# Four-layer conditional residual stack: q's loads, the late sequences' scaling and the small weights' place in the queue, and the last dense product in three fp32r terms

### What is the reference?

```python
x = x + einsum('bsi,boi->bso', x, L0_weight[adapter])            # layer 0: one 512x512 weight per sequence
x = x + L1(x)                                                     # layer 1: attention on a paged cache
x = x + einsum('bct,bcd->bdt', x, L2_weights[subject])            # layer 2: a 32x32 weight per sequence
x = x + L3(x)                                                     # layer 3: dense + gated low rank

# L1: 32 query heads, 8 key heads, 128 wide, 512 cached keys + 32 new ones
q, k, v = x @ Wq.T, x @ Wk.T, x @ Wv.T;  q, k = rope(rmsnorm(q)), rope(rmsnorm(k))
scores = q @ concat(k_cache[block_table], k) * SCALE, masked by the sequence's length
o = softmax(scores) @ concat(v_cache[block_table], v);  return o @ Wo.T
# L3
base = einsum('btd,od->bto', x, W);  logits = x @ Wr.T + language bias
gates = softmax of the two largest logits;  h = einsum('btd,erd->bter', x, A)
return base + 2 * einsum('bter,bte,eor->bto', h, gates, B)
```

### What does the change do?

- q's load for sequence b+2, instead of b+1, stands in the turn of sequence b, behind the split of sequence b's q; sequence 3's load goes ahead of the loop.
- The totals of each sequence are inverted in the loop, in place of one reciprocal near the end, and it is the inverses that are turned.
- In the last two sequences GpSimd scales only the 512 cached columns of a pair, and the new columns' copy carries the scale. Of the eight half divisions of heads 0 to 3 in between, head 0's two stay, later; heads 1 to 3 are divided behind.
- The loads of heads 16 to 31 are issued ahead of the 32 small weights of layer 2.
- The last dense product takes high and low parts of W3 and of x: three fp32r products for one fp32 product. ScalarE makes the high parts, VectorE W3's low part, GpSimd that of x.

```diff
             for b in range(2, K_KEPT):
                 load_new_k(b, b)
                 load_pages(b, b)
+                if b == 2:
+                    sp.wait_ge(s_qlo, 4)
+                    load_q(3, 1)
...
                     store_o(b - 2, c)
-                    if not isinstance(t, int) or b + 1 < NB:
-                        sp.wait_ge(s_qlo, 2 * b)
+                    if not isinstance(t, int) or b + 2 < NB:
+                        sp.wait_ge(s_qlo, 2 * (b + 1))
                     sp.wait_ge(s_pvn, HALVES * (b - 1))
                     load_new_v(b, c)
-                    if not isinstance(t, int) or b + 1 < NB:
-                        load_q(b + 1, 1 - c)
+                    if not isinstance(t, int) or b + 2 < NB:
+                        load_q(b + 2, c)
...
             sp.dma_start(res1[:, :, :], x1_dram.rearrange("(t p) n -> p t n", p=P)).then_inc(s_late, 16)
+            with sp.Fori(2, HK // 2) as i:
+                load_pair(i)
             sp.wait_ge(s_subject, 16)
...
                     sp.dma_start(w2_sb[q, t, q], w2[bass.ds(subj[b], 1)].rearrange("o c d -> (o c) d"))\
                       .then_inc(s_late2, 16)
-            with sp.Fori(2, HK // 2) as i:
-                load_pair(i)
...
-                if isinstance(t, int) and x * PER >= FIRST_LATE and t == NT - 1:
-                    pool.wait_ge(s_norm, PER * (x + 1) - FIRST_LATE)
-                pool.wait_ge(s_exp, PER * (k + 1))
+                late = x * PER - FIRST_LATE
+                if isinstance(t, int) and late >= 0 and t == NT - 1:
+                    pool.wait_ge(s_inv_late, late + PER)
+                    scale = inverse_late[:, late:late + PER].unsqueeze(2)
+                else:
+                    pool.wait_ge(s_exp, PER * (k + 1))
+                    scale = one[:, 0:1].unsqueeze(1)
...
-                pool.tensor_tensor(probs[:, n % (2 * PER)], probs[:, n % (2 * PER)],
-                                   inverse_late[:, x:x + 1].to_broadcast([P, KEYS]), ALU.mult)\
+                main = probs[:, n % (2 * PER), 0:L]
+                pool.tensor_tensor(main, main, inverse_late[:, x:x + 1].to_broadcast([P, L]), ALU.mult)\
...
-                    else:
-                        if early == HK:
-                            pool.wait_ge(s_oin[0], 64)
-                        half = NORMED // 2
-                        last = divide(0, (early - HK) // 2, slice(early % 2 * half, early % 2 * half + half))
-                        if early % 2 == 1:
-                            last.then_inc(s_onorm, 1)
+                    elif early in (HK + PER, HK + PER + 2):
+                        pool.wait_ge(s_oin[0], 64)
+                        half = slice(0, NORMED // 2) if early == HK + PER else slice(NORMED // 2, NORMED)
+                        divide(0, 0, half).then_inc(s_onorm, 1)
...
-            for n in range(G, HEADS):
+            for n in range(1, HEADS):
                 head(0, n)
...
+            pool.wait_ge(s_olo, HQ)
+            for t in range(NT):
+                pool.wait_ge(s_r3hi, t + 1)
+                pool.tensor_tensor(r3t_lo[:, t], r3t[:, t], r3t_hi[:, t].bitcast(F32), ALU.subtract)\
+                    .then_inc(s_r3lo, 1)
...
+            for k in range(KC):
+                act.activation(w3_hi[:, k], w3_sb[:, k], ACT.Copy).then_inc(s_w3hi, 1)
...
             def base(t):
+                pe.wait_ge(s_w3lo, KC)
+                pe.wait_ge(s_r3lo, t + 1)
                 for k in range(KC):
-                    pe.matmul(acc[t][:, :], r3t[:, t, k], w3_sb[:, k], start=(k == 0), stop=False)
+                    for a, w in ((r3t_hi, w3_hi), (r3t_hi, w3_lo), (r3t_lo, w3_hi)):
+                        pe.matmul(acc[t][:, :], a[:, t, k], w[:, k],
+                                  start=(k == 0 and a is r3t_hi and w is w3_hi), stop=False)
...
-                    dve.wait_ge(s_totals, 1)
-                    dve.reciprocal(inverse[:, :], pt_ps[1][:, 0:HK * NB]).then_inc(s_inv, 1)
+                    dve.wait_ge(s_invturn, 1)
+                    dve.tensor_copy(inverse[:, :], pt_ps[1][:, 0:HK * NB]).then_inc(s_inv, 1)
...
+                if n % HK == 1 and after_start(p - 1) and (not late or n <= FIRST_LATE + 1):
+                    sums, inverses = (x.rearrange("p (k b) -> p k b", b=NB)[:, :, bass.ds(TB * t + n // HK - 1, 1)]
+                                      for x in (total, inverse_q))
+                    dve.wait_ge(s_exp, p - 1)
+                    dve.reciprocal(inverses, sums).then_inc(s_invq, 1)
...
             dve.wait_ge(s_late, 16 * 4)
+            for k in range(KC):
+                dve.wait_ge(s_w3hi, k + 1)
+                dve.tensor_tensor(w3_lo[:, k], w3_sb[:, k], w3_hi[:, k].bitcast(F32), ALU.subtract)\
+                   .then_inc(s_w3lo, 1)
```

More of the change, by code:

```diff
@@ L127, in build @@
     ctx = ExitStack()
-    stage_a, stage_b, stage_c = ExitStack(), ExitStack(), ExitStack()
+    stage_a, stage_b, stage_c, stage_d = (ExitStack() for _ in range(4))
     with ctx:
@@ L211, in build @@
         total = sb("total", [P, HK * NB])
+        inverse_q = sb("inverse_q", [P, HK * NB])
         kt23 = sb("kt23", [P, 2, SLOTS, HK * PSIZE])
@@ L261, in build @@
         res3 = sc("res3", [P, NT, HID])
-        sc("gap1", [P, 2 * P])
+        sc("gap1", [P, 3 * P])
         inv_b = [sc("inv_b0", [P, NB, P]), inv_b1]
@@ L265, in build, with sd @@
         stage_c.close()
+        def sd(name, shape, dt=F32):
+            return stage_d.enter_context(nc.sbuf_tensor(name, shape, dt))
+        r3t_hi = sd("r3t_hi", [P, NT, KC, P], F32R)
+        r3t_lo = sd("r3t_lo", [P, NT, KC, P], F32R)
+        sd("gap2", [P, (133504 - 32768) // 4])
+        w3_hi = sd("w3_hi", [P, KC, HID], F32R)
+        w3_lo = sd("w3_lo", [P, KC, HID], F32R)
+        stage_d.close()
         def gated_ps(t):
@@ L322, in build @@
         s_pvn = sem("s_pvn")
-        s_totals = sem("s_totals")
+        s_invq = sem("s_invq")
+        s_invturn = sem("s_invturn")
         s_inv_late = sem("s_inv_late")
@@ L345, in build @@
         s_r3t = sem("s_r3t")
+        s_w3hi = sem("s_w3hi")
+        s_w3lo = sem("s_w3lo")
+        s_r3hi = sem("s_r3hi")
+        s_r3lo = sem("s_r3lo")
         s_hid = sem("s_hid")
@@ L571, in load_pair @@
                 for c in range(2):
-                    sp.wait_ge(s_onorm, HEADS * (i - 1) + G * (c + 1))
+                    sp.wait_ge(s_onorm, HEADS * (i - 1) + G * (c + 1) + 1)
                     load_inverse(2 * i + c, c)
@@ L662, in new_columns @@
                     pool.wait_ge(s_nt, k - 1)
-                if isinstance(t, int) and x * PER >= FIRST_LATE and t == NT - 1:
-                    pool.wait_ge(s_norm, PER * (x + 1) - FIRST_LATE)
-                pool.wait_ge(s_exp, PER * (k + 1))
+                late = x * PER - FIRST_LATE
[5 more added lines that the diff above has]
+                    scale = one[:, 0:1].unsqueeze(1)
                 columns = probs[:, x % 2 * PER:x % 2 * PER + PER, L:KEYS]
-                pool.tensor_tensor(new_p[:, x % 2], columns, one[:, 0:1].unsqueeze(1).to_broadcast([P, PER, PSIZE]),
-                                   ALU.mult).then_inc(s_newp, 1)
+                pool.tensor_tensor(new_p[:, x % 2], columns, scale.to_broadcast([P, PER, PSIZE]), ALU.mult)\
+                    .then_inc(s_newp, 1)
                 if rows:
@@ L904, in head @@
                     act.wait_ge(s_o_late, LATE)
-                act.wait_ge(s_onorm, h + 1)
+                act.wait_ge(s_onorm, h + 2)
                 if after_start(h - 1):
@@ L916, in _ @@
                     head(i, n)
+            act.wait_ge(s_late, 16 * 4)
+            act.wait_ge(s_onorm, HQ + 1)
+            for k in range(KC):
+                act.activation(w3_hi[:, k], w3_sb[:, k], ACT.Copy).then_inc(s_w3hi, 1)
             for t in range(NT):
@@ L920, in _ @@
                    .then_inc(s_r3t, 1)
+            act.wait_ge(s_olo, HQ)
+            for t in range(2):
+                act.wait_ge(s_r3t, t + 1)
+                act.activation(r3t_hi[:, t], r3t[:, t], ACT.Copy).then_inc(s_r3hi, 1)
             act.wait_ge(s_gap, 1)
             act.activation(gate[:, 1], gate[:, 0], ACT.Exp).then_inc(s_gexp, 1)
+            for t in range(2, NT):
+                act.wait_ge(s_r3t, t + 1)
+                act.activation(r3t_hi[:, t], r3t[:, t], ACT.Copy).then_inc(s_r3hi, 1)
         @block.tensor
@@ L1084, in slot @@
                 if isinstance(t, int) and t == NT - 1 and n == TURN_TOTALS:
+                    pe.wait_ge(s_invq, NORMED)
                     for f in range(HALVES):
-                        last = pe.transpose(pt_ps[1][:, f * P:(f + 1) * P], total[:, f * P:(f + 1) * P], ident)
-                    last.then_inc(s_totals, 1)
+                        last = pe.transpose(pt_ps[1][:, f * P:(f + 1) * P], inverse_q[:, f * P:(f + 1) * P], ident)
+                    last.then_inc(s_invturn, 1)
             pe.wait_ge(s_blank, 1)
@@ L1298, in _ @@
```

(12 more changed lines are left out.)

### Where does the old version spend its time?

How to read it: one execution, slowest core, us unless ns; L and a number is a source line. 1 busy time by engine, 2 the same in 40 slices (tenths; PEclk the granted TensorE clock), 3 DMA queues, 4 the chain that set the end, 5 groups by cost and what they waited for, 6 DMA issues and landing times. The chain is left out here.

```text
span 1280.8 us, 27534 instructions
## 1 busy us (share of the span) xinstructions
PE 1171.8 (91%) x7914; PEld 1006.3 (79%) x7914; DVE 834.3 (65%) x1831; ACT 813.4 (64%) x1823; POOL 665.8 (52%) x650
## 2 busy tenths in 40 slices
PE   2799997799999699989999999999997799879998
PEld 1467676688878699989999899989997677667773
DVE  6567886688716577767777777767776546254552
ACT  2267686688837588878888888878885522122210
POOL 0366689988701355645556455555566755053300
PEclk9899999999999899999999999999998999989999
DMA  9999667555566799899898989889996476676001
GB/s 348 412 403 360 234 188 223 186 180 178 161 176 168 241 297 302 277 311 289 278 314 266 306 294 310 289 290 311 314 290 229 146 277 216 198 248 196 1 1 66
DMA packets 223008, 312.93 MB, mean 244 GB/s; under 512 B 20420, under 2 KB 184516, under 8 KB 213828
## 3 DMA queue, kind: packets, MB, share of 16 engines
q1 hardware_dynamic: 201570, 244.00, 57.2%
q0 software_dynamic: 20480, 67.13, 15.6%
q10 hardware_dynamic: 866, 0.79, 0.2%
HBM read 265.57 MB, written 46.27 MB: 243 GB/s over the span
## 5 line engine op out<-in xcount | busy, mean ns | idle before, releaser
L615 POOL DMA_INDIRECT vt<-vcache,v_now x256 | 286.3, 1118 | 70.6 <-issue 57.2
L1057 PE MATMUL o_ps<-probs_t,vt 128*128 128x128 f32 x2048 | 274.3, 278 | 0.7 <-issue 0.7
L1357 DVE CUSTOM_DVE_ANT_0 probs<-s_ps,mask 128x544 f32<-128x544 f32 x256 | 184.0, 719 | 127.7 <-issue 126.8
L1057 PEld LDWEIGHTS o_ps<-probs_t,vt 128*128 128x128 f32 x2048 | 252.7, 194 | 1.7 <-issue 0.9
L870 ACT ACTIVATE probs_t<-pt_ps 128x512 f32<-128x512 f32 x256 | 151.7, 593 | 82.5 <-PE pt_ps L1035 79.1
L888 ACT ACTIVATE probs<-probs,low 128x544 f32<-128x544 f32 x256 | 190.0, 742 | 0.1
L1314 DVE TENSOR_TENSOR k_lo<-kt,k_hi 128x544 fp32r<-128x544 f32 x256 | 185.6, 725 | 4.7 <-ACT k_hi L827 4.7
L1035 PE MATMUL pt_ps<-const,probs 128*128 128x128 f32 x1024 | 156.5, 276 | 28.1 <-ACT probs L888 21.1
L1020 PE MATMUL s_ps<-k_hi,q_hi 128*128 128x288 f32 (+1 forms) x512 | 170.4, 333 | 2.3 <-DVE low L1357 2.3
L827 ACT ACTIVATE k_hi<-kt 128x544 fp32r<-128x544 f32 x256 | 167.0, 653 | 0.0
L957 PE MATMUL proj_ps<-w_hi,x1t_hi 128*128 128x512 f32 x384 | 158.1, 412 | 5.1 <-ACT square L858 2.6
(11 more groups left out here) (117 smaller groups left out, 2209.4 us busy)
## 6 DMA issues: line engine op xcount, KB each, us to landing
kt<-kcache SPq DMA_DIRECT2D x512, 128.0 KB
w_sb<-w SPq DMA_DIRECT2D x33, 1024.0 KB, 11.7
w_raw<-wqkv SPq DMA_DIRECT2D x22, 1024.0 KB, 6.1
qk_scratch<-staged SPq DMA_DIRECT2D x80, 256.0 KB, 3.4
q_raw<-qk_scratch SPq DMA_DIRECT2D x32, 512.0 KB, 7.4
o_scratch<-o_sb SPq DMA_DIRECT2D x31, 512.0 KB
inv_b<-inv_scratch SPq DMA_DIRECT2D x8, 1920.0 KB, 11.4
o_raw<-o_scratch SPq DMA_DIRECT2D x7, 2048.0 KB, 11.5
```

The source lines that it names most:

```text
L615: pool.indirect_dma_start(vt[:, k, j], None, vcache.rearrange("r (f n) -> (r f) n", f=HALVES), bass.IndirectOffsetOnAxis(ap=v_now[:, c, f ...
L1057: last = pe.matmul(o_ps[:, h, 0:P], vt[:, f, j, h * D:(h + 1) * D], probs_t[:, n % 2, j * P:(j + 1) * P], start=(j == 0), stop=False)
L1357: dve.tensor_tensor_reduce(probs[:, n % (2 * PER)], scores_ps, mask[:, n // HK % 2], -SCALE, 3e38, ALU.add, ALU.min, low[:, n % 4:n % 4 + 1])\
```

### How fast was the old version?

| what | us |
|---|---|
| time, median of 3 runs (lowest to highest) | 1288.64 (1288.04 to 1289.52) |
| the profiled execution's own time | 1282.67 |
| its span in the profile | 1280.8 |
| TensorE busy (share of the span) | 1171.8 (91%) |
| VectorE busy | 834.3 (65%) |
| ScalarE busy | 813.4 (64%) |
| GpSimd busy | 665.8 (52%) |
| attention, from the first split of q to the first output product | 377 to 1022 |
| output product | 1022 to 1223 |
| layers 2 and 3 | 1223 to the end |

### Faster or slower?

| | before | after |
|---|---|---|
| time, median (lowest to highest) | 1288.34 (1280.86 to 1289.52) | 1249.46 (1247.40 to 1253.87) |
| profiled execution: time, span | 1282.67, 1280.8 | 1247.40, 1245.6 |
| TensorE busy | 1171.8 (91%) | 1161.6 (93%) |

A forecast was written before the change was run, and what follows sets the result against it. TensorE was taken to bound the kernel almost everywhere, so gains at four places add: 17 + 5 + 14 + 5 = 41 us, from 1288.6 to 1248 us, with a range of 1237 to 1264 us.

The forecast's parts named there:

- q's loads: Attention: loading q a sequence earlier removes most of TensorE's 21.1 us wait for softmax rows behind q's split; 17 us off.
- Late sequences: Last two sequences: TensorE waited 6.4 and 5.0 us for GpSimd's products; moving six of eight half divisions takes 5 us off.
- the divisions that move behind it are needed later than they come: Late sequences: half divisions moved off GpSimd's late work still arrive before they are needed; no loss was counted.
- Order of the small weights: Output product: loading heads ahead of 32 small weight loads saves 12 us of waiting and 2 us of slow clock.
- The last dense product, high and low parts in three fp32r products for one in fp32: Last layer: three fp32r matmuls take 0.71 us against 0.858 us for one fp32; 32 products save 5 us.
- The splits fit into idle time: Last layer: the dense product's splits fit idle time of ScalarE, VectorE and GpSimd; no cost was counted.
- The named way to a slower kernel: Attention: sync queue, held for q's split, issues key pages late; 1.5 us lost in some 28 sequences, near 1292 us; slower 0.02.

### Why was the prediction right, and where its terms were not?

The time was forecast at 1248 us and is 1249.46 us. The cause of the gain is that TensorE stands still less, at three places, and has a shorter product at a fourth; each part, undone alone in the changed kernel, gives its time back: q's loads, issued a sequence earlier, 14.7 us; the loads of heads 16 to 31, issued ahead of the 32 small weights of layer 2, 14.8 us; GpSimd's lighter scaling in the last two sequences 4.7 us; the dense product in three fp32r terms 5.3 us. The four make 39.5 us; 38.9 us were measured. Each of these is a difference of two medians of four executions that spread over 5 to 9 us, so none is good to better than a few us; for the two small ones some executions overlap, and the stretches of the traces in items 2 and 4 carry the reading.

1. **q's loads, forecast at 17 us: too much, 12.3 us up to the late sequences by the traces, 14.7 us by undoing it alone.** The mechanism was right: ScalarE's split of q waited for its load, and TensorE's 21.1 us of wait behind it are gone. The step that failed is the size, which took nearly the whole wait as gain. The load of the new v stood next to q's in the same queue, behind the same 16 page loads. In sequences 2 to 29 it was issued 13.0 to 20.5 us ahead of its first use before, and 4.4 to 9.3 us ahead after; once q was early, v was the late one and TensorE waited 13.1 us for it. With q's loads put back alone TensorE waited 21.5 us again for the softmax rows behind q's split, and no wait for v was seen; with o's store and the loads of v and q issued ahead of the pages the wait for v was 1.1 us and the kernel took 1236.05 us. The timeline of the sync engine in the changed kernel shows the order:

```profile
529.15 0.66 SPq L489 DMA_DIRECT2D vn<-v_scratch  x1
529.99 0.97 SPq L414 DMA_DIRECT2D q_raw<-qk_scratch  x1
541.97 8.52 SPq L409 DMA_DIRECT2D kt<-kcache  x16
550.68 0.33 SPq L418 DMA_DIRECT2D kt<-qk_scratch  x1
551.29 0.35 SPq L521 DMA_DIRECT2D o_scratch<-o_sb  x1
551.98 0.39 SPq L489 DMA_DIRECT2D vn<-v_scratch  x1
```

   And its chain of waits shows what that cost at this point:

```profile
531.13 5.36 issue
...
551.98 4.80 DMA vn<-v_scratch
556.83 0.50 PE o_ps L1104 x8
```

   At the end of a turn of the loop 5.36 us pass before the sync engine issues again, then 16 page numbers and 16 page loads, and only then v: 22.8 us from one load of v to the next, where TensorE needs 18.11 us for a sequence. The three other steps of such a turn are shorter (16.9 to 17.9 us behind this one), but over the 16 sequences from 552.0 to 850.9 us the mean is 18.7 us, with no wait of the sync engine in them: its issue is a little slower than TensorE.

2. **Late sequences, forecast at 5 us with nothing given back: 10.9 us in the trace (9.4 us in four others with the new scaling), of which 3.6 came back ahead of the first output product and 2.8 in its first two heads.** The size was too small: TensorE's waits for GpSimd's scaling and copying fell from 11.4 to 4.5 us, 6.9 us where 5 were taken; where the rest comes from was not separated (the turn of the totals, the last pairs' shorter ends, VectorE's reciprocals moved ahead of the masking). With the old scaling put back alone the waits were 6.4 and 5.0 us again and the kernel took 1254.2 us, 4.7 us more: the net effect is near the 5 us forecast only because a larger gain and a loss, neither of them in the sum, partly cancel. The step that failed is "the divisions that move behind it are needed later than they come". They are, but they run beside VectorE's splits of the first heads. The timelines of GpSimd and VectorE in the changed kernel:

```profile
993.76 7.52 POOL L704 TENSOR_TENSOR o_raw<-o_raw,inv_b 128x960 f32<-128x960 f32 x3
```

```profile
996.45 2.79 DVE L1434 TENSOR_TENSOR o_lo<-o_raw,o_hi 128x1024 fp32r<-128x1024 f32 x1 [4.12 <-ACT wo_hi L936]
999.16 2.67 DVE L1438 TENSOR_TENSOR wo_lo<-wo_raw,wo_hi 128x512 fp32r<-128x512 f32 x1
...
1002.36 1.21 DVE L1434 TENSOR_TENSOR o_lo<-o_raw,o_hi 128x1024 fp32r<-128x1024 f32 x1
1003.49 0.68 DVE L1438 TENSOR_TENSOR wo_lo<-wo_raw,wo_hi 128x512 fp32r<-128x512 f32 x1
```

   Three divisions fill GpSimd until 1001.28 us. The two splits beside them took 2.79 and 2.67 us; the same splits right behind took 1.21 and 0.68 us, and 1.22 and 0.69 us in the run with the old scaling, where GpSimd stood still. TensorE started its first output product 5.4 us after attention's last product with v instead of 1.8 us. The Trainium skill's page "SBUF — State Buffer", section "Who interferes with whom", says that a VectorE instruction with two inputs in SBUF contends with a GpSimd instruction that reads SBUF, and that whichever was issued first keeps the other waiting; this trace agrees that they contend, with 2.79 us beside 1.21.

3. **Order of the small weights, forecast at 14 us: right in mechanism and size.** The forecast was that heads 16 to 31, loaded ahead of the 32 small weights, would no longer be late: 12 us of standing still and 2 us of lower clock. The step from head 15 to head 16 (between the starts of their first weight loads) fell from 18.1 to 5.4 us and the next one from 7.9 to 5.5 us, 15.0 us together. TensorE's waits in the output product, the kernel before first and the kernel after below:

```profile
PE acc L1107 <- DVE wo_lo L1391: 19.7, 8, 12.2
```

```profile
PE acc L1145 <- DVE wo_lo L1438: 12.4, 7, 5.4
```

   The longest, 12.2 us at head 16, is gone; the longest after, 5.4 us, is that of item 2. The whole output product gained 10.2 us, since other steps grew: the first two by 2.8 us (item 2 and the lower clock behind the new hole) and the one from head 13 to head 14 from 5.5 to 7.9 us. There VectorE's two splits took 3.10 and 2.72 us beside four GpSimd divisions (1082.16 to 1093.46 us), as in item 2: the earlier loads also moved the divisions. With the small weights' loads put first again, alone, the step to head 16 was 17.7 us and the kernel took 1264.27 us.

4. **The last dense product, high and low parts in three fp32r products for one in fp32, forecast at 5 us: right.** Three fp32r matmuls of 512 columns took 3 x 0.232 = 0.697 us against 0.858 us for one in fp32; 32 x 0.161 = 5.2 us. The stretch from layer 2 on went from 57.8 to 52.6 us, and back to 57.8 us with the fp32 product alone put back. "The splits fit into idle time" held by a margin that had not been looked at: GpSimd's low parts of x run beside VectorE's work on the gates (last section).

5. The named way to a slower kernel, key pages issued late behind the new wait for q's split, did not come: no wait of a microsecond or more for pages is among TensorE's or ScalarE's waits in attention. (Its price, 28 x 1.5 = 42 us, gives about 1290 us on top of the forecast, not 1292.)

By stretches of the two traces the errors partly offset each other: 4.7 us less than forecast from q, 2.3 us more from the late sequences after what came back ahead of the first output product (10.9 - 3.6 against 5), 3.8 us less in the output product, and by the spans the gain is 35.2 us where 41 were forecast. The medians differ by 38.9 us, more than the two profiled spans do, so the closeness of the total is partly luck.

### What carries over to other kernels?

When one load in a queue is late, look at what stands beside it with the same slack: moving it alone hands the wait to its neighbour, and here the neighbour took 13.1 of the 21.1 us. Compare, too, the time that the queue's engine needs to issue a turn of the loop with the time that the turn's work takes: where they are this close (18.5 to 18.7 us a sequence against 18.11), a better order buys a lead that the loop uses up. Small loads that need an issue each belong behind the large ones that are needed sooner; 32 of them held up a 15.6 us load and cost some 15 us. Work moved to GpSimd "where there is time" still slowed VectorE's two-input instructions beside it (2.79 us for 1.21), so ask what VectorE does in that stretch and whether TensorE waits for it.

### What did the runs show of the hardware that was not expected?

- **Short VectorE instructions beside GpSimd.** In the last layer GpSimd's six products of 128x512 (7.58 us) run beside VectorE's work on the gates. The timeline of VectorE in the kernel after, and below it the same instructions before, with GpSimd idle:

```profile
1213.49 1.02 DVE L1475 CAST top_f<-top_at 128x64 f32<-128x64 uint32 x1
...
1214.78 2.30 DVE L1482 TENSOR_TENSOR picks<-const,top_f 128x64 f32<-128x64 f32 x2
1217.15 1.11 DVE L1485 TENSOR_TENSOR gate<-gate 128x8 f32<-128x8 f32 x1
```

```profile
1243.91 0.19 DVE L1424 CAST top_f<-top_at 128x64 f32<-128x64 uint32 x1
...
1244.38 0.31 DVE L1431 TENSOR_TENSOR picks<-const,top_f 128x64 f32<-128x64 f32 x2
1244.76 0.17 DVE L1434 TENSOR_TENSOR gate<-gate 128x8 f32<-128x8 f32 x1
```

  An instruction on eight columns went from 0.17 to 1.11 us, near the 7.58 / 6 = 1.26 us of one GpSimd product, so the loss is per instruction and not by size. Not every kind was slowed: the TENSOR_SCALAR and the RECIPROCAL on eight columns between these took 0.16 and 0.20 us in both kernels. VectorE's gates took 11.8 us (1211.13 to 1222.89) instead of 6.2 us; TensorE was busy with the dense product until 1227.43 us, so nothing of it showed in the time. With 5 us less work there it would be expected to (1227.43 - 1222.89 = 4.5 us of margin).

- **The loop of the sync engine.** The gap at its return to the start was 5.36 to 5.81 us in the changed kernel, once every four sequences, and the page loads followed each other every 8.52 / 16 = 0.53 us. The Trainium skill's page "Runtime: NRT & Kernel Launch", section "Instruction fetch mechanics", says that a taken branch out of the fetched window stalls for a fetch; no run here shows whether that is what fills the gap.

- **The clock behind a short hole.** In the 5.4 us without matmuls ahead of the output product the granted clock was 0.74 of 2.4 GHz on the mean, so part of it at the lower level of 1.2 GHz. It was 0.50 from 1002 to 1005 us, with TensorE at work again, and 1.00 from 1007 us on. The 24 matmuls of the first head took 7.65 us, where head 14 took 5.83 us at 1.00. This hole in TensorE's work cost about 1.8 us more than its length.
